# Turning attention outputs through DRAM in a two-layer cross-attention kernel

## What was changed

After each unit SyncE now writes the value rows of `oT` to DRAM, head by head, and each sum row d times beside them (`value_rows`, eight transfers in layer 0, six in layer 1). After a batch one transfer (`gather`) reads both back with the features on the partitions (`aT`), and VectorE takes the reciprocal of the sums and multiplies (`divide`). Operations "o", "a0" and "a1", `normalise` and the copy to `fT` are gone; the projection reads `aT`. Writes and reads of keys and queries get slots outside those ahead of the rows of maxima (`outside`, `reads`). In the first 32 slots pieces and filling matmuls come in every third slot, three pieces or four fillers, in place of one or two in each. Some due slots and one clamp are moved.

```diff
+GATHER_AT, DIVIDE_AT = 4, (13, 9)
+def gather_at(layer, b):
+    return EVACUATE[LAST_UNIT[layer, b]] + (2 if (layer, b) == (1, B - 1) else GATHER_AT)
+def divide_at(layer, b):
+    return EVACUATE[LAST_UNIT[layer, b]] + (3 if (layer, b) == (1, B - 1) else DIVIDE_AT[layer or b == B - 1])
...
-DUE = {"k0": (0, 8, 76, 140), "q0": (0, 18, 90, 154), "v": (0, 44, 136, 200), "k1": (12, 112, 230, 250), "c0": (100,)}
+DUE = {"k0": (0, 8, 76, 130), "q0": (0, 18, 88, 138), "v": (0, 44, 140, 200), "k1": (12, 96, 230, 250), "c0": (100,)}
-FILL = 2
+FILL, GROUP = 4, 3
...
-    small += [(EVACUATE[n] + 3, "o", n) for n in range(len(UNITS))]
...
         if k < LB:
-            credit = 1 - len(row)
+            credit = GROUP if k % GROUP == GROUP - 1 else 0
...
+def outside(t, first, last):
+    while first <= t % UNIT_SLOTS <= last:
+        t += 1
+    return t
 def write_at(i):
-    return max(split_at(i) + WRITE_AT + 4 * (i > 0 and split_at(i) == split_at(i - 1)), SPLITS[i][0])
+    t = max(split_at(i) + WRITE_AT + 4 * (i > 0 and split_at(i) == split_at(i - 1)), SPLITS[i][0])
+    return t if t < LB else outside(t, 4, MAX_AT + 1)
+def reads():
...
+    at, taken = {}, set()
+    for key in sorted(first, key=first.get):
+        t = outside(first[key], 2, MAX_AT + 1)
+        while (t - MAX_AT - 2) // UNIT_SLOTS in taken:
+            t = outside(t + 1, 2, MAX_AT + 1)
+        taken.add((t - MAX_AT - 2) // UNIT_SLOTS)
+        at[key] = t
+    return at
...
+        def value_rows(n):
+            layer, b, u = UNITS[n]
+            d = HD[layer]
+            sp.wait_ge(s_oe, n + 1)
+            for j in range(BANKS):
+                row = j // 2 * P + u * GH * d + j % 2 * 2 * d if layer == 0 else (u * UH + 2 * j) * d
+                sp.dma_start(od[layer][b, 0, row:row + 2 * d, :].rearrange("(i r) q -> r i q", i=2),
+                             oT[VW * j:VW * j + d, n % 2, :].rearrange("r (i q) -> r i q", i=2)).then_inc(s_ow[n % 2], 16)
+            parts_ = HALVES if layer == 0 else 1
+            k = BANKS // parts_
+            for h in range(parts_):
+                row = h * P + u * GH * d if layer == 0 else u * UH * d
+                to = od[layer][b, 1, row:row + k * 2 * d, :].rearrange("(p i r) q -> p i r q", p=k, i=2)
+                of = oT[VW * k * h + d:VW * (k * h + k - 1) + d + 1:VW, n % 2, :].rearrange("p (i q) -> p i q", i=2)
+                for i in range(2):
+                    sp.dma_start(to[:, i], of[:, i:i + 1, :].to_broadcast([k, d, LQ])).then_inc(s_ow[n % 2], 16)
+        def gather(layer, b):
+            n = LAST_UNIT[layer, b]
+            for k in (n - 1, n):
+                sp.wait_ge(s_ow[k % 2], rows_count(k))
+            i = ATTENDED.index((layer, b))
+            if i > 0:
+                before, c = ATTENDED[i - 1]
+                full(sp, f"w{before}", c)
+            sp.dma_start(aT[:], od[layer][b:b + 1].rearrange("o s (c p) q -> p (o s) c q", p=P)).then_inc(s_at, 16)
...
             for k in range(END + 1):
                 for n, b in ops_at(k, ("m",)):
                     max_rows(b)
+                if k - 1 in EVACUATE:
+                    value_rows(EVACUATE.index(k - 1))
+                for layer, b in ATTENDED:
+                    if gather_at(layer, b) == k:
+                        gather(layer, b)
...
-                    if k == (b - 1) * BATCH_SLOTS + 2 * UNIT_SLOTS:
+                    if k == (b - 1) * BATCH_SLOTS + 2 * UNIT_SLOTS + MAX_AT:
                         clamp(b)
...
+            def divide(layer, b):
+                dve.wait_ge(s_at, 16 * (ATTENDED.index((layer, b)) + 1))
+                v, w = (aT[:, k].rearrange("p c q -> p (c q)") for k in range(2))
+                chain.link(dve, dve.reciprocal(w, w))
+                dve.tensor_tensor(v, v, w, ALU.mult).then_inc(s_an, 1)
...
                 if n > 1:
-                    full(act, "o", n - 2)
+                    act.wait_ge(s_ow[n % 2], rows_count(n - 2))
...
-                elif n == "o":
-                    pe.wait_ge(s_oe, b + 1)
-                    for i in range(2 * QT):
-                        ins = pe.transpose(m[:, i * P:(i + 1) * P], oT[:, b % 2, i * P:(i + 1) * P], ident[:])
...
-                    if k < LB and not PIECES.get(k):
+                    if k < LB and k % GROUP == GROUP - 1 and not PIECES.get(k):
```

More of the change, by code:

```diff
@@ L94 @@
 LAST_PV = EVACUATE[-1]
+LAST_UNIT = {**{(0, b): (b + 1) * NU[0] - 1 for b in range(B)}, **{(1, b): L1_FIRST + (b + 1) * NU[1] - 1 for b in range(B)}}
+GATHER_AT, DIVIDE_AT = 4, (13, 9)
[3 more added lines that the diff above has]
+    return EVACUATE[LAST_UNIT[layer, b]] + (3 if (layer, b) == (1, B - 1) else DIVIDE_AT[layer or b == B - 1])
+ATTENDED = sorted(LAST_UNIT, key=LAST_UNIT.get)
 NORM_AT = 3
@@ L101 @@
 K1_AT = (4, BATCH_SLOTS + 8, 3 * BATCH_SLOTS - 40, 3 * BATCH_SLOTS)
-DUE = {"k0": (0, 8, 76, 140), "q0": (0, 18, 90, 154), "v": (0, 44, 136, 200), "k1": (12, 112, 230, 250), "c0": (100,)}
+DUE = {"k0": (0, 8, 76, 130), "q0": (0, 18, 88, 138), "v": (0, 44, 140, 200), "k1": (12, 96, 230, 250), "c0": (100,)}
 MAX_AT = 7
-FILL = 2
+FILL, GROUP = 4, 3
 XR_AT = 8
 WRITE_AT = 6
-PARTS = {"k0": 4, "q0": 4, "v": 2, "k1": 4, "q1": 4, "c0": 4, "a": 1, "y": 1, "w": 4, "f": 4, "p": 8, "m": 1, "o": 1, "flag": 1}
+PARTS = {"k0": 4, "q0": 4, "v": 2, "k1": 4, "q1": 4, "c0": 4, "y": 1, "w": 4, "f": 4, "p": 8, "m": 1, "flag": 1}
 def affine_at(t):
@@ L128, in schedule @@
     small = [(UNIT_SLOTS * (n + 1) + MAX_AT, "m", n) for n in range(len(UNITS))]
-    small += [(EVACUATE[n] + 3, "o", n) for n in range(len(UNITS))]
-    small.sort()
     large = [(n, b) for b in range(B) for n in ("k0", "q0", "v0", "v1", "v2", "v3", "k1_0", "k1_1")]
     for b in range(B):
-        large += [(n, b) for n in ("a0", "w0", "y1", "q1", "a1", "w1", "y2", "f0", "f1", "f2", "f3", "p0", "p1")]
+        large += [(n, b) for n in ("w0", "y1", "q1", "w1", "y2", "f0", "f1", "f2", "f3", "p0", "p1")]
     large.append(("c0", 0))
@@ L142, in ready @@
     def ready(n, b):
-        last = {0: (b + 1) * NU[0] - 1, 1: L1_FIRST + (b + 1) * NU[1] - 1}
         after = {"k0": lambda: [(("k1_1", b - 2), 10)] if b > 1 else [],
                  "q0": lambda: [(("k0", b), 0), (("q0", b - 1), 12)], "v": lambda: [(("k0", b), 0)], "k1": lambda: [(("k0", b), 0)],
[L147 to L150, removed]
+                 "y1": lambda: [(("w0", b), centre_at(used["w0", b]) - used["w0", b] + 2)] + ([(("q1", b - 1), 0)] if b else []) if ("w0", b) in used else [(("w0", b), 0)], "q1": lambda: [(("y1", b), 1)],
+                 "w": lambda: [],
+                 "y2": lambda: [(("w1", b), NORM_AT + 3), (("f3", b - 1) if b else ("q1", B - 1), 0)], "f": lambda: [(("y2", b), 1)] + ([(("p1", b - 1), 0)] if b else []) + [((f"f{i}", b), GELU_AT[1] if i + 2 == int(n[1]) else 0) for i in range(int(n[1]))],
                  "p": lambda: [(("f3", b), 1 if b == B - 1 else GELU_AT[1] + 2)] + [((f"p{i}", b), 0) for i in range(int(n[1]))], "c0": lambda: []}
@@ L154, in ready @@
         second = 16 * (n == "k1_1")
-        at = {"k0": w + (8 if b == 1 else -6), "q0": w, "v": w + 10, "k1": K1_AT[b] + second, "c0": 40}.get(key, 0)
+        at = divide_at(int(n[1]), b) + 1 if n[0] == "w" else {"k0": w + (8 if b == 1 else -6), "q0": w, "v": w + 10, "k1": K1_AT[b] + second, "c0": 40}.get(key, 0)
         for op, d in after[key]():
@@ L166, in due @@
             return DUE[key][b] + (16 * (n == "k1_1") if key == "k1" else 8 * int(n[1]) if key == "v" else 0)
-        return (ready(n, b) or 0) + (2 if n[0] in "awy" else 16)
+        return (ready(n, b) or 0) + (2 if n[0] in "wy" else 16)
     bank_of, bank_free, last_bank, now = {}, [0, 0], (len(first) - 1) % 2, None
@@ L185, in finish @@
         used[op] = k + 1 + (done == k)
-        bank_free[bank_of[op]] = used[op] + 2 + (FULL_AT if op[0][:2] in ("k0", "q0", "k1", "q1") else 0)
+        bank_free[bank_of[op]] = used[op] + 2 + (FULL_AT + 1 if op[0][:2] in ("k0", "q0", "k1", "q1") else 0)
     k, cut, done = 0, -SPACING, None
@@ L246, in split_at @@
     return at if at < 0 else at + FULL_AT + 1 if at % UNIT_SLOTS <= 5 else UNIT_SLOTS * -(-at // UNIT_SLOTS)
+def outside(t, first, last):
+    while first <= t % UNIT_SLOTS <= last:
+        t += 1
+    return t
 def write_at(i):
-    return max(split_at(i) + WRITE_AT + 4 * (i > 0 and split_at(i) == split_at(i - 1)), SPLITS[i][0])
+    t = max(split_at(i) + WRITE_AT + 4 * (i > 0 and split_at(i) == split_at(i - 1)), SPLITS[i][0])
+    return t if t < LB else outside(t, 4, MAX_AT + 1)
+def reads():
+    first = {}
+    for b in range(1, B):
+        first[0, b] = max((b - 1) * BATCH_SLOTS + LB if b > 1 else 0, write_at(SPLIT["q0", b]) + 8)
+    for n in range(L1_FIRST, len(UNITS)):
+        _, b, u = UNITS[n]
+        c = n - L1_FIRST
+        used = n - CS + 1 if c >= CS else (B - 2 + c - 1) * NU[0] if c >= 2 else 0
+        made = max(write_at(SPLIT[key, b]) for key in ("q1", f"k1_{u}"))
```

(33 more changed lines are left out.)

## What the kernel has to compute

```python
# layer 0 (mask added to the scores, zero in the data; b batch, k key head, g group)
q = x @ Wq + bq; k = ctx @ Wk + bk; v = ctx @ Wv + bv
attn = softmax(q . k / sqrt(8) + mask)
out = attn . v                                   # (b, l, 256)
x = layer_norm(out @ Wo + bo + x) * gamma + beta
# layer 1
y = layer_norm(x) * ln1_w + ln1_b
attn = softmax(mask((y @ q_w + q_b) . (ctx @ k_w + k_b) / sqrt(16)))
h = (attn . (ctx @ v_w + v_b)) @ cproj_w + cproj_b + x
out = h + gelu(layer_norm2(h) @ fc_w + fc_b) @ proj_w + proj_b
```

## Where the time went without the edit

| stretch, us | PE busy | DVE busy | ACT busy | PEclk | DMA share |
|---|---|---|---|---|---|
| 20 to 45 | 23.57 | 13.86 | 2.70 | 0.93 | 0.57 |
| 45 to 110 | 61.83 | 48.86 | 41.79 | 1.00 | 0.36 |
| 110 to 210 | 86.24 | 72.58 | 68.29 | 0.99 | 0.39 |
| 210 to 310 | 85.18 | 68.04 | 63.47 | 0.94 | 0.21 |
| 310 to 330 | 18.64 | 14.09 | 14.21 | 1.00 | 0.64 |
| 330 to 400 | 61.06 | 50.41 | 47.04 | 0.95 | 0.31 |
| 400 to 470 | 68.41 | 36.80 | 49.48 | 1.00 | 0.03 |
| 470 to 490 | 13.45 | 7.21 | 3.10 | 0.87 | 0.04 |

### Profiler output for the unedited kernel

How to read it: one execution, slowest core, us unless ns; L and a number is a source line. 1 busy time by engine, 2 the same in 40 slices (tenths; PEclk the granted TensorE clock), 3 DMA queues, 4 the chain that set the end, 5 groups by cost and what they waited for, 6 DMA issues and landing times.

```text
span 511.0 us, 7524 instructions
## 1 busy us (share of the span) xinstructions
PE 445.6 (87%) x2698; PEld 202.7 (40%) x2701; DVE 325.3 (64%) x594; ACT 301.8 (59%) x591; POOL 133.5 (26%) x217
## 2 busy tenths in 40 slices
PE   5799998999789999188997999788989999898867
PEld 4323332323223323022233232434555666575755
DVE  4567768777697778067776866757769676515210
ACT  3101567777667776056885658556768557867031
POOL 5205531334244250042223612121401021100000
PEclk9899999999999999689999999979999999999879
DMA  7871275126120038401144123733233000000000
GB/s 235 225 226 57 59 161 131 54 64 138 61 84 16 18 85 193 154 1 43 32 125 133 38 63 80 234 110 94 67 98 96 13 12 2 3 12 10 10 12 21
DMA packets 35290, 41.78 MB, mean 82 GB/s; under 512 B 4016, under 2 KB 30356, under 8 KB 34164
## 3 DMA queue, kind: packets, MB, share of 16 engines
q1 hardware_dynamic: 33052, 39.95, 28.2%
q10 hardware_dynamic: 2200, 1.33, 0.9%
HBM read 25.38 MB, written 15.60 MB: 80 GB/s over the span
## 4 chain that ended last, share of the span: by engine, by line
PE 64%; ACT 9%; DVE 8%; DMA 8%; issue 4%; SPq 4%; POOL 2%; ACTq 0%; POOLq 0%; DVEq 0%
PE sc L1114 13%; PE outp L1166 9%; PE st L1134 6%; PE misc L1279 6%; DMA stack<-mrows 5%; PE misc L1271 5%; ACT pt L980 4%; PE outp L1169 4%; PE misc L1197 4%; PE st L1140 4%; SPq L551 3%; PE misc L1190 3%; DVE mx L851 3%; PE misc L1184 3%; PE misc L1244 2%
## 5 line engine op out<-in xcount | busy, mean ns | idle before, releaser
L851 DVE TENSOR_REDUCE mx<-sc 128x1 f32<-128x512 f32 x384 | 250.0, 686 | 118.4 <-PE sc L1114 118.1
L980 ACT ACTIVATE pt<-st 128x512 f32<-128x512 f32 x256 | 146.2, 599 | 84.1 <-PE st L1134 83.1
L980 ACT ACTIVATE pt<-st,kmcol 128x512 f32<-128x512 f32 x128 | 85.8, 691 | 46.8 <-PE st L1140 46.2
L1114 PE MATMUL sc<-stack 48*128 48x512 bf16 (+1 forms) x320 | 108.7, 387 | 2.2 <-DVE mx L851 1.1
L1134 PE MATMUL st<-stack 51*128 51x512 bf16 x256 | 86.3, 388 | 17.1 <-DMA stack<-mrows 12.5
L1166 PE MATMUL outp<-pt,vs 128*9 128x512 f32 x512 | 67.8, 602 | 0.0
L1114 PEld LDWEIGHTS sc<-stack 48*128 48x128 bf16 (+1 forms) x320 | 23.3, 95 | 81.7 <-DVE mx L851 48.2
L765 POOL CAST mparts<-mx 128x16 bf16<-128x16 f32 x24 | 5.5, 230 | 177.7 <-DVE mx L851 177.2
L1134 PEld LDWEIGHTS st<-stack 51*128 51x128 bf16 x256 | 19.5, 93 | 44.0 <-ACT pt L980 23.2
L1271 PE MATMUL misc<-fT,wmlp 128*128 128x256 f32 x128 | 33.8, 399 | 3.0 <-ACT fT L1032 3.0
L1197 PE MATMUL misc<-cxT,wk 128*128 128x256 f32 x96 | 31.5, 441 | 5.2 <-DMA wk<-in_Wk 5.2
(11 more groups left out here) (93 smaller groups left out, 492.6 us busy)
## 6 DMA issues: line engine op xcount, KB each, us to landing
kd<-parts SPq DMA_DIRECT2D x48, 128.0 KB
qd<-parts SPq DMA_DIRECT2D x45, 128.0 KB
ks<-kd SPq DMA_DIRECT2D x4, 800.0 KB
stack<-kd SPq DMA_DIRECT2D x4, 800.0 KB
stack<-qd SPq DMA_DIRECT2D x6, 384.0 KB, 7.6
cxT<-in_ctxT SPq DMA_DIRECT2D x4, 512.0 KB, 4.4
wmlp<-in_mask SPq DMA_DIRECT2D x1, 2048.0 KB, 8.4
qs<-qd SPq DMA_DIRECT2D x4, 400.0 KB
```

Of the source, the lines that this page charges most:

```text
L851: dve.tensor_reduce(mx[:, n % 2, c:c + 1], sc[k % SR][:], AX.X, ALU.max, negate=True).then_inc(s_sr, 1)
L980: act.activation(pt[:, s % 3, j, :], stb[k % TR][:], ACT.Exp, bias=bias).then_inc(s_ex, 1)
L1114: ins = pe.matmul(sc[k % SR][:], left, right, start=True, stop=not more)
```

## Timing with the edit

The kernel now needs 3.9% more time.

The changed kernel took 536.25 us (median of four, 532.88 to 558.36), the kernel before 516.2 us in the same runs: 1.039 times the time, interval 1.028 to 1.049. It is slower by about 20 us. The profiled execution took 537.79 us, with a span of 535.9 us and a mean granted TensorE clock of 0.911, against 0.967 before. Executions of one kernel can differ here by 20 us and more when TensorE stays at half clock longer, so ratios are taken from the executions at the higher clock alone (here without the one of 558.36 us), and the granted clock is told beside a time where it matters.

The account below looks back on a forecast made before the run. TensorE was taken to set the pace between 45 and 470 us. The terms 21 + 5 + 10 - 8 - 2 gave 26 us less, from 515 to 489 us, with 8 chances in 10 for 473 to 513.

Parts of the forecast that it names:

- terms for the turn through DRAM alone (21 + 5 - 8 - 2): Turns off TensorE 21 us, its bank wait 5 us, against 8 us for added transfers and 2 us at the end.
- 21 us of turns leave TensorE's path: In TensorE's order, matmuls turning value products (15.7 us) and attended rows (5.3 us) go, counted as 21 us gained.
- TensorE's busy share: Between 45 and 470 us TensorE busy 83 to 98% of the stretches, VectorE and ScalarE under 76%.
- VectorE: no change: VectorE loses 9.6 us of products and 6 us of small reciprocals, gets eight 128x512 operation pairs, 11 us.
- The transfers: About 176 more, issued by SyncE ahead of rows of maxima, 0.79 us each, 6 us a unit; mostly hidden, charged 8 us.
- The end: Final turn by issues, landing, gather and division takes some 12 us, replacing a wait as long: 2 us more.
- 10 us from the moved slots: Reads and writes kept off slots before rows of maxima save 10 of TensorE's 12.5 us wait for them.
- The start: The beginning of the kernel was said to hardly move; no time was counted for it.
- The wait for the bank that the scaling frees: TensorE's 8.9 us wait for a bank freed by VectorE's scaling goes; 5 us counted as gain.
- The rival that I gave 540 us: SyncE's queue late behind writes, maxima rows some 3 us late in each of 24 units; slower by over 1%: 0.16.

## Looking back

### Why the prediction was wrong

The forecast was 26 us less, 489 us; the kernel became 20 us slower, 536.25 us.

**The step that failed, and the main cause.** The forecast charged the added transfers with 8 us of late rows of maxima and 2 us at the very end, and put the wait for the turned rows at nothing at the other seven batch ends. Its terms for the turn through DRAM alone (21 + 5 - 8 - 2) made it a gain of 16 us. A kernel with all the other parts of the change, which turns the outputs on TensorE, takes 495.2 us: measured, the turn through DRAM is a loss of 41 us.

At each of the eight batch ends the products now go through a chain in which everything waits in order: issues by SyncE, landing of the writes, read-back (3.9 us), reciprocal (3.35 us), product (0.7 us). At the end of layer 0 it took 21 us from ScalarE's copy to the first projection matmul. SyncE stands still for 29.9 us in all ahead of the read-backs and holds the rows of maxima meanwhile, VectorE stands still for 26.5 us and makes no maxima, and TensorE, which meets the projection in its own order, stands still for 37.7 us, at four of the ends. At seven of them its clock falls to half: the half-clock time is 97 us, against 28 us in the kernel of 495.2 us. When the same transfers are issued and nothing waits for them, the kernel takes 489.3 us at a granted clock of 0.965, and up to 515.7 us at 0.910, always less than the changed kernel (532.9 us and more).

**"21 us of turns leave TensorE's path": not measured by itself.** Where nothing on TensorE differs but one unit's four turns (0.7 us), most of their time came back. This is so between the ends of the first and the second unit of layer 1, both kernels at full clock. ScalarE's copies there (start us, us, instruction), in the kernel before

```profile
338.60 0.58 ACT L987 COPY oT<-outp 128x512 f32<-128x512 f32 x1
...
355.34 0.58 ACT L987 COPY oT<-outp 128x512 f32<-128x512 f32 x1
```

and in the changed one

```profile
336.97 0.58 ACT L1045 COPY oT<-outp 128x512 f32<-128x512 f32 x1
...
353.11 0.58 ACT L1045 COPY oT<-outp 128x512 f32<-128x512 f32 x1
```

are 16.74 and 16.14 us apart: 0.60 us less. It is not so everywhere. In layer 0 of the kernel before the second and the third interval between such copies take 13.80 and 13.87 us, though TensorE is busy 12.65 us in the one and 13.79 us in the other. So TensorE's busy share (85 to 98% by the table before, not 83) does not give the price of work taken from it. The kernel in which nothing waits for the transfers is at best 6 us under the one that turns on TensorE, but in its trace rows of maxima come late (18.8 us of waits, against 0.9 us), so the worth of all the turns stays open.

**"VectorE: no change": wrong.** I took 0.7 us for the reciprocal from other operations of its size. It takes 3.35 us, 26.8 us in all. The Trainium skill, "VectorE: DVE Perf Modes", "First, the fixed hardware budget", says that a reciprocal is a hardware iterative divide with a repeat count of 8; the trace agrees in direction, 3.35 us against 0.69 us for a product of 128x512, 4.8 times. The kernel before showed only small reciprocals, 249 ns each:

```profile
L860 DVE RECIPROCAL rec<-misc 128x16 f32<-128x16 f32 x24 | 6.0, 249 | 5.6 <-PE misc L1244 5.6
```

Yet without the reciprocals alone the kernel took 535.4 us, no less: the wait for the read-back stood ahead of the same place.

**The transfers: the charge was put in the wrong place.** I charged 176 issues at 0.79 us and 8 us of late rows of maxima. The issues are cheaper (median 0.31 us for a value row, 0.49 us for a sum row), and late rows of maxima cost 9.4 us, near the 8 us; 7.1 us of it lie at three batch ends, the rest in two early units. What the sum left out was that a transfer has to be waited for at a fixed place in three engines' orders, eight times. The 12 us that I gave to the chain at the very end I did not ask for at the other seven ends, where I took it as hidden.

**The end: mis-sized.** I charged 2 us. From the last unit's copy to the end the changed kernel takes 51.7 us, and the kernel of 495.2 us, where TensorE turns, 39.4 us: 12 us more. TensorE waits 12.24 us for the last divided rows there, and a further 3.14 us for a product of the MLP that stood behind the division in VectorE's order.

**"10 us from the moved slots": right in direction, mis-sized.** With the other parts of the change alone the kernel becomes 20 us faster: the waits for rows of maxima, 12.5 and 4.1 us in the kernel before, fall to 0.9 us. The groups of three and the due slots are among these parts, so the 20 us are not all the transfers' slots. The start, which I took to stay, moves a little too: the first unit's copy, at 73.4 us in the kernel before, comes 2.1 us earlier there and 5.6 us earlier in the changed kernel.

**The wait for the bank that the scaling frees, 8.9 us, of which I counted 5:** it is gone, but what that gave was not measured by itself.

**The rival that I gave 540 us** came near the time by luck. It named a secondary cause, rows of maxima 3 us late in each of 24 units, where the trace has five waits of 9.4 us in all. Nor does its sum come out: 24 times 3 us on 489 us would be 561 us.

**What the pairs of runs say.** No delay could be taken away alone. Later divisions gave 542.1 us, and with the rows of maxima issued first too 534.5 us at best; the reciprocals left out alone gave 535.4 us; all of this together 511.2 us. The delays lie one behind the other, and the longer one hides the shorter.

### What to carry to other kernels

Moving work from an engine to transfers pays only if nothing in any engine's order waits for them; count the whole chain (issue, landing, read-back, first use) against the slots between, at every place where it occurs. Before crediting work that is taken from a busy engine, find a stretch of the loop in which nothing else differs and look whether it gets shorter: here one unit gave back 0.60 us for 0.7 us of turns, while elsewhere 1.14 us more of matmuls went with only 0.07 us. When a change has several parts, the scheduling part can be worth having without the rest: here it gave 20 us alone.

### What was not expected of the hardware

- A 128x512 f32 reciprocal on VectorE took 3.35 us, a product of that shape 0.69 us.
- After a stop of under 6 us TensorE worked for 28 us without an idle moment in the record at half clock (granted 0.50), in the kernel without reciprocals; in the kernel whose transfers nothing waits for it did so for 54 us, from 270 to 324 us.
- The same kernel, with the later divisions and the rows of maxima first, took 534.5 us at a granted clock of 0.930 and 561.0 us at 0.866: with stops of several us in it, its time varied from one execution to the next far more than that of the kernel with the moved slots alone, 493.4 to 495.7 us.
